# The last product's 43 late tiles in three reduced passes instead of plain fp32, with fewer tiles inside the search

### What does this kernel compute?

```python
z = leaky_relu(_lap_mul(A, x) @ W1 + b1, 0.1)
d2 = maximum(sq[:, None] + sq[None, :] - 2.0 * (z @ z.T), 0.0)
S = exp(-sqrt(d2 + 1e-10) / 2)
S = where(rank of the entry in its row < 4, S, 0.0)     # the four nearest rows
A2 = S + A
out = d[:, None] * (A2 @ (d[:, None] * x)) @ W2 + b2    # d = 1 / sqrt(row sum of A2)
return x + out
```

### What does the change do?

The search keeps 12 tiles of the last product between its blocks instead of 15, at other blocks. ACT makes the weights and roots of a group one block earlier, and GpSimd its totals. Of the 52 tiles then left, the first nine stay plain fp32, and 43 go through three passes: ACT makes the high parts, DVE the low parts, in the order of the blocks of the gather (25 tiles to 16 blocks), in the buffers that the sweeps used. The places at which the gathered sums enter move by up to three tiles.

```diff
-EARLY = 15
+EARLY = 12
...
-AFTER = dict(zip((9, 10, 11, 12, 13, 14, 15, 17, 18, 19, 21, 22, 24, 25, 26), EARLY_TILES))
+AFTER = dict(zip((9, 10, 11, 12, 13, 14, 16, 17, 19, 21, 22, 24), EARLY_TILES))
...
-NEAR_IN = {14: (0, 0), 20: (0, 1), 26: (0, 2), 32: (0, 3), 38: (1, 0), 44: (1, 1), 48: (1, 2)}
-FOLD_IN = 35
+PLAIN = len(KEPT[0]) + len(KEPT[1]) + RAW
+SPLIT_TILES = LATE[PLAIN:]
+def behind(n):
+    return (16 * n - 5) // 25
+NEAR_IN = {14: (0, 0), 20: (0, 1), 26: (0, 2), 33: (0, 3), 39: (1, 0), 45: (1, 1), 51: (1, 2)}
+FOLD_IN = 37
...
# ACT
+            def split_late(n):
+                h, t = SPLIT_TILES[n]
+                g, m = t // GROUP, sx_no[LAST + h, t // GROUP] - sx_swept
+                if n == 0:
+                    wait_done(act, LAST + LATE[0][0], LATE[0][1])
+                if n == 0 or SPLIT_TILES[n - 1] < (h, GROUP * g):
+                    act.wait_ge(gp, len(GP) * (settled_in(GROUP * g + GROUP - 1) + 1))
+                    if m >= 2:
+                        act.wait_ge(tile_done, NK * LAST + sx_last[m - 2])
+                    nc.scalar.copy(split_x[:, (sx_swept + m) % 2, :, 0, :], operand[0][:, GROUP * g:GROUP * (g + 1), :]
+                                   ).then_inc(sx_hi, 1)
+                wait_tile(act, LAST + h, t)
+                if n >= HI:
+                    wait_done(act, LAST + SPLIT_TILES[n - HI][0], SPLIT_TILES[n - HI][1])
+                nc.scalar.copy(hi[:, (hi_swept + n) % HI, :], loaded(LAST + h, t)).then_inc(hi_ready, 1)
...
+                if g >= 0 and k % GROUP == 1:
+                    weigh(g)
                 if g >= 0 and k % GROUP == 2:
-                    weigh(g)
-                if g >= 0 and k % GROUP == 3:
                     root(g)
...
# ACT and DVE, in the loop over the gathered blocks
             for k in range(NK):
+                while late < len(SPLIT_TILES) and behind(late) <= k:
+                    split_late(late)
+                    late += 1
...
# DVE, split_late(n)
+                nc.vector.tensor_tensor(lo[:, (lo_swept + n) % LO, :], loaded(LAST + h, t),
+                                        hi[:, (hi_swept + n) % HI, :].bitcast(F32), ALU.subtract).then_inc(lo_ready, 1)
...
# GpSimd
-            for k in range(ADD_FROM, NK):
-                add_squares(k)
+            for k in range(ADD_FROM - 1, NK):
+                if k >= ADD_FROM:
+                    add_squares(k)
                 g = k // GROUP - 1
-                if k % GROUP == 2:
+                if k % GROUP == 1 and g >= 0:
                     total(g)
...
# TensorE
+            def in_three(s, t):
+                ...
+                for w, tile in ((x_hi, tile_lo), (x_hi, tile_hi), (x_lo, tile_hi)):
+                    for b in range(4):
+                        ins = nc.tensor.matmul(ps[:, 4 * half + b, :], w, tile[:, b * BANK:(b + 1) * BANK],
+                                               start=False, stop=True, skip_group_check=True)
+                ins.then_inc(tile_done, 1)
...
-                whole(LAST + h, t)
+                if n < PLAIN:
+                    whole(LAST + h, t)
+                else:
+                    in_three(LAST + h, t)
```

More of the change, by code:

```diff
@@ L178 @@
 LOADED = [(0, t) for t in EARLY_TILES] + [(h, t) for h, t in LATE if t not in KEPT[h]]
-NEAR_IN = {14: (0, 0), 20: (0, 1), 26: (0, 2), 32: (0, 3), 38: (1, 0), 44: (1, 1), 48: (1, 2)}
-FOLD_IN = 35
+PLAIN = len(KEPT[0]) + len(KEPT[1]) + RAW
+SPLIT_TILES = LATE[PLAIN:]
+assert all(at_ not in [(h, t) for h in range(2) for t in KEPT[h]] for at_ in SPLIT_TILES)
+def behind(n):
+    return (16 * n - 5) // 25
+NEAR_IN = {14: (0, 0), 20: (0, 1), 26: (0, 2), 33: (0, 3), 39: (1, 0), 45: (1, 1), 51: (1, 2)}
+FOLD_IN = 37
 COPY_AFTER, FOLD_AFTER = 18, 20
@@ L261, in graph_layers @@
                 sx_end.append(NK * s + t + GROUP)
+    hi_swept, lo_swept, sx_swept = len(hi_tile), len(lo_tile), len(sx_end)
+    late_sx = []
+    for n, (h, t) in enumerate(SPLIT_TILES):
+        hi_no[LAST + h, t], lo_no[LAST + h, t] = hi_swept + n, lo_swept + n
+        if not late_sx or late_sx[-1] != (h, t // GROUP):
+            late_sx.append((h, t // GROUP))
+            sx_no[LAST + h, t // GROUP] = sx_swept + len(late_sx) - 1
+    sx_last = [[done_at[LAST + h, t] for h, t in SPLIT_TILES if (h, t // GROUP) == at_][-1] for at_ in late_sx]
     hi_end = [[u for n, u in enumerate(hi_tile) if n % HI == j][-1] for j in range(HI)]
@@ L545, in load_last @@
                 s_, t_ = last_before[s, t]
-                if s_ < LAST and t_ not in WHOLE[s_]:
+                if (s_, t_) in lo_no:
                     sp.wait_ge(lo_ready, lo_no[s_, t_] + 1)
@@ L899, in _ @@
                 root(g)
+            late = 0
             for k in range(NK):
+                while late < len(SPLIT_TILES) and behind(late) <= k:
+                    split_late(late)
+                    late += 1
                 if k == NK - 1:
@@ L1163, in epilogue, with split_late @@
                     yield from norm_stats(e, range(half * HK, (half + 1) * HK), v, when)
+            def split_late(n):
+                h, t = SPLIT_TILES[n]
+                m = sx_no[LAST + h, t // GROUP]
+                if n == 0:
+                    wait_done(dve, LAST + LATE[0][0], LATE[0][1])
+                if n == 0 or SPLIT_TILES[n - 1] < (h, t - t % GROUP):
+                    rows_ = slice(t - t % GROUP, t - t % GROUP + GROUP)
+                    dve.wait_ge(sx_hi, m + 1)
+                    nc.vector.tensor_tensor(split_x[:, m % 2, :, 1, :], operand[0][:, rows_, :],
+                                            split_x[:, m % 2, :, 0, :].bitcast(F32), ALU.subtract).then_inc(sx_lo, 1)
+                dve.wait_ge(hi_ready, hi_swept + n + 1)
+                if n >= LO:
+                    wait_done(dve, LAST + SPLIT_TILES[n - LO][0], SPLIT_TILES[n - LO][1])
+                nc.vector.tensor_tensor(lo[:, (lo_swept + n) % LO, :], loaded(LAST + h, t),
+                                        hi[:, (hi_swept + n) % HI, :].bitcast(F32), ALU.subtract).then_inc(lo_ready, 1)
             def fold_out(e, pieces):
@@ L1444, in whole @@
                                            start=(t == FIRST[half]), stop=True, skip_group_check=True)
+                ins.then_inc(tile_done, 1)
+            def in_three(s, t):
+                half, m = SWEEPS[s][1], sx_no[s, t // GROUP]
+                pe.wait_ge(sx_lo, m + 1)
+                pe.wait_ge(hi_ready, hi_no[s, t] + 1)
+                pe.wait_ge(lo_ready, lo_no[s, t] + 1)
+                x_hi, x_lo = split_x[:, m % 2, t % GROUP, 0, :], split_x[:, m % 2, t % GROUP, 1, :]
+                tile_hi, tile_lo = hi[:, hi_no[s, t] % HI, :], lo[:, lo_no[s, t] % LO, :]
+                for w, tile in ((x_hi, tile_lo), (x_hi, tile_hi), (x_lo, tile_hi)):
+                    for b in range(4):
+                        ins = nc.tensor.matmul(ps[:, 4 * half + b, :], w, tile[:, b * BANK:(b + 1) * BANK],
+                                               start=False, stop=True, skip_group_check=True)
                 ins.then_inc(tile_done, 1)
```

### What does the profiler show before the change?

The page is one execution under the profiler, slowest core; times in us unless marked ns, Lnnn a source line. Parts: engine busy times, 40 slices in busy tenths (PEclk is TensorE's granted clock), DMA queues, the critical chain, the costliest instruction groups (busy, mean ns, idle before and its releaser), DMA issues.

```text
span 1683.0 us, 19258 instructions
## 1 busy us (share of the span) xinstructions
PE 1603.7 (95%) x6570; PEld 1181.5 (70%) x6570; DVE 1344.7 (80%) x1151; ACT 1130.8 (67%) x1311; POOL 297.4 (18%) x262
## 2 busy tenths in 40 slices
PE   3699898999999999999999999999998999999998
PEld 3377676778878777877778687777786666654454
DVE  6788889878888888888888888888789999991122
ACT  7878877777867878877767667766565556552232
POOL 4000000000000000000000000000016555667775
PEclk9799999999999999999999999999999999999999
DMA  5499896989889898989889796988400332129996
GB/s 192 176 356 362 303 382 220 356 320 353 325 328 367 294 373 299 378 329 376 329 317 374 279 378 249 372 314 319 190 1 26 107 106 82 38 98 366 344 322 236
DMA packets 76332, 460.00 MB, mean 273 GB/s; under 512 B 9376, under 2 KB 19040, under 8 KB 22112
## 3 DMA queue, kind: packets, MB, share of 16 engines
q1 hardware_dynamic: 72160, 450.62, 72.4%
q0 software_dynamic: 4096, 8.40, 1.5%
HBM read 454.75 MB, written 4.19 MB: 273 GB/s over the span
## 4 chain that ended last, share of the span: by engine, by line
PE 75%; DVE 12%; ACT 6%; DMA 4%; issue 3%; ACTq 0%; SPq 0%; DVEq 0%
PE ps L1514 50%; PE ps L1442 13%; DVE lo L979 5%; DMA raw<-adj_t 3%; PE ps L1413 3%; PE ps L1415 2%; PE ps L1414 2%; PE ps L1375 2%; ACT hi L731 2%; DVE sm L1207 2%; DVE sm L1202 2%; PE ps L1417 1%; ACT operand L649 1%; DVE sq_wide L935 1%; ACT operand L758 1%
## 5 line engine op out<-in xcount | busy, mean ns | idle before, releaser
L979 DVE TENSOR_TENSOR lo<-raw,hi 128x2048 fp32r<-128x2048 f32 x345 | 789.0, 2290 | 145.8 <-PE ps L1514 106.8
L1514 PE MATMUL ps<-hi,split_x 128*128 128x512 f32 x2896 | 720.5, 391 | 0.0
L1514 PEld LDWEIGHTS ps<-hi,split_x 128*128 128x128 f32 x2896 | 545.1, 188 | 118.6
L731 ACT CAST hi<-raw 128x2048 fp32r<-128x2048 f32 x230 | 437.8, 1913 | 160.1 <-DMA raw<-adj_t 143.2
L1514 PE MATMUL ps<-lo,split_x 128*128 128x512 f32 x1448 | 407.2, 403 | 23.0 <-DVE lo L979 21.7
L1514 PEld LDWEIGHTS ps<-lo,split_x 128*128 128x128 f32 x1448 | 259.3, 188 | 113.6 <-issue 49.6
L728 ACT ACTIVATE hi<-raw 128x2048 fp32r<-128x2048 f32 x123 | 235.6, 1917 | 68.1 <-DMA raw<-adj 34.6
L1322 POOL TENSOR_TENSOR res<-res,bias_last 128x2048 f32<-128x2048 f32 x2 | 9.2, 4614 | 1178.5 <-DVE neg_sq L1250 1178.5
L1442 PE MATMUL ps<-raw,operand 128*128 128x512 f32 x472 | 206.3, 592 | 0.0
L1442 PEld LDWEIGHTS ps<-raw,operand 128*128 128x128 f32 x472 | 89.1, 190 | 103.7 <-issue 102.4
L1358 POOL DMA_INDIRECT operand<-rows,sm x128 | 122.0, 953 | 41.2 <-issue 37.2
(11 more groups left out here) (215 smaller groups left out, 1420.1 us busy)
## 6 DMA issues: line engine op xcount, KB each, us to landing
raw<-adj_t SPq DMA_DIRECT2D x354, 1024.0 KB, 5.4
raw<-adj SPq DMA_DIRECT2D x64, 1024.0 KB, 5.1
kept<-adj_t SPq DMA_DIRECT2D x5, 1024.0 KB, 9.7
operand<-rows,sm POOLq DMA_INDIRECT x128, 4.8
rows<-operand SPq DMA_DIRECT2D x7, 256.0 KB, 5.7
out<-res SPq DMA_DIRECT2D x7, 256.0 KB, 8.0
rows<-operand SPq DMA_DIRECT2D x1, 192.0 KB, 2.1
out<-res SPq DMA_DIRECT2D x1, 192.0 KB, 2.1
```

Of the source, the lines that this page charges most:

```text
L731: nc.scalar.copy(hi[:, n % HI, :], tile).then_inc(hi_ready, 1)
L979: nc.vector.tensor_tensor(lo[:, n % LO, :], loaded(s, t), hi[:, n_hi % HI, :].bitcast(F32), ALU.subtract).then_inc(lo_ready, 1)
L1514: ins = nc.tensor.matmul(ps[:, 4 * half + b, :], w, tile[:, b * BANK:(b + 1) * BANK], start=(t == 0 and j == 0), stop=True, skip_group_che ...
```

### How fast was the old version?

| what | value |
|---|---|
| median of three runs | 1683.69 us |
| the profiled execution, its own time | 1684.8 us |
| its span | 1683.0 us |
| TensorE, DVE, ACT, GpSimd busy | 95%, 80%, 67%, 18% |
| HBM read | 454.75 MB, 273 GB/s over the span |

### Did it help?

Slower: a run takes 3.2% more time than it did.

The change makes the kernel slower: a median of 1738.42 us (1734.12 to 1742.05, four runs) against 1683.11 us of the kernel before on the same chip, ratio 1.032, 95% interval 1.0298 to 1.0342. The profiled execution has a span of 1740.0 us, 57.0 us more than the 1683.0 of before.

A forecast was written before the change was run, and what follows sets the result against it. The last gather was taken to set the end. Closing two DVE gaps gave 4.6 us and slack behind that gather up to 2.7: a gain of 4.6 to 7.3, taken as 6, so 1677.7 us, range 1672 to 1685.

The forecast's parts named there:

- I expect no slowing: GpSimd's gathers beside the new 2.3 us DVE subtractions: claimed to keep 0.94 us each, 160 us for all.
- the strongest way to the slow side: Long subtractions or fuller DMA queues slow the gathers by 8%, 13 us, giving 1691 us; slower at all had chance 0.15.
- The two gaps of DVE before its reciprocals: DVE's waits for ACT's square root in blocks 26 and 30: 2.13 + 2.50 = 4.6 us, claimed to close.
- slack behind the last gather: Kernel end: last gather, landing and scaling give 1675.1, its sum ran at 1677.83; up to 2.7 us claimed gain.
- sweep pace: TensorE's three-pass late tiles: 60 us / 22 = 2.73 us each as in the sweeps, 117 us for 43.

### Why was the prediction wrong?

The forecast was a gain of 6 us, to 1677.7 us. The kernel took 1738.42 us, 55 us more than before.

**The main cause.** The 43 new low parts are DVE subtractions with two inputs from SBUF, 2.29 us each, and they run beside GpSimd's 128 gathers. A gather that starts while such an instruction runs is held until it ends, and itself ends 0.82 us behind it. 43 gathers started inside one and took 2.45 us in place of 0.94, so 1.5 us more each and 65 us in all. The gathers stretched from 159.7 to 224.6 us, and they set the end. Three runs show it. With one-input maxima of the same length in place of the subtractions, the changed kernel took 1680.46 us, 58 us less (1693.61 us where the small scratch of the maxima lay between the large buffers; the 13 us were lost ahead of the search). With 43 useless two-input subtractions added to the kernel before, and nothing else, that kernel took 1739.98 us in its one execution. With 43 one-input maxima added instead, the gathers kept 951 ns. So it is not DVE's being busy, nor the casts of ACT, nor fuller load queues.

The Trainium skill has this under "SBUF — State Buffer", section "Who interferes with whom": a DVE instruction with two SBUF inputs contends with a GpSimd instruction that reads SBUF, since the second input comes through the read interface that both share. The traces agree: the instructions on DVE with one SBUF input (the index searches of 4.42 us, the maxima) or with the other from PSUM (the last additions, 0.35 us) held no gather; only the first gather of each kernel, which starts in an index search, took about 1.17 us, in all eight traces alike. Another sentence of that page, in "SBUF: two separate sides", says that whichever starts first gets the pair for its whole instruction. Here the measurement differs on GpSimd's side: a subtraction started 0.12 us into a gather, ran its usual 2.29 us, and the gather its usual 0.94; another, that started 0.04 us into one, did the same. Only at the very start did a gather delay DVE. In the kernel before:

```profile
1646.50 0.48 DVE L1186 TENSOR_TENSOR operand<-operand 128x256 f32<-128x256 f32 x1 [7.02 <-ACT operand L798]
...
1646.52 0.95 POOL L1358 DMA_INDIRECT operand<-rows,sm  x1 [0.30 <-issue]
```

Here the two start within 0.02 us, the gather is not held, and the addition takes 0.48 us in place of 0.43.

**The step that failed.** The forecast said that "a gather that overlapped a DVE addition took 0.94 us, as the others, so I expect no slowing". The two lines behind it were a gather at 1669.02 and an addition at 1669.17. That gather had started 0.15 us ahead of the addition, so it was never in the case that mattered. The trace of before had the other case too. Its timelines of DVE and GpSimd:

```profile
1628.38 0.43 DVE L1186 TENSOR_TENSOR operand<-operand 128x256 f32<-128x256 f32 x1 [0.73 <-ACT operand L798]
...
1628.45 1.18 POOL L1358 DMA_INDIRECT operand<-rows,sm  x1 [0.30 <-issue]
```

Here the gather starts 0.07 us after the addition and takes 1.18 us: to the addition's end at 1628.81, and 0.82 us on. Four such gathers took over 1.05 us in the kernel before, 0.7 us above the usual together, because its two-input instructions behind the search last 0.43 and 0.29 us. The new ones are five times as long and hold a gather for up to 2.1 us.

**The size of the risk.** The forecast did name long subtractions as the strongest way to the slow side, but priced it at 8%, 13 us, without a row. The gathers stretched by 64.9 / 159.7 = 41%. The price could have been had from the line above: 43 instructions of 2.29 us, a gather every 1.25 us, so nearly always one that starts inside and waits for one to two microseconds, some 65 us in all (an estimate from these rows).

**What held.** The two gaps of DVE before its reciprocals closed, and the first gather started at 1503.3 (forecast 1504.7, before 1509.3). The forecast had up to 2.7 us of slack behind the last gather; 1.9 us of it were seen (12.1 us from its start to the end, before 14.0). In the changed kernel the gathers and what follows them set the end, as the forecast said. With one-input maxima the time was 1680.46 us, inside the forecast range; it was the hold that carried it out. That range was not reached in the way forecast, though: the span then ended 16.3 us after the last gather's start, since TensorE was still at its late tiles.

**Off in size.** TensorE was taken at its sweep pace of 2.73 us a late tile, 117 us for 43. With one-input maxima in place of the subtractions its 43 three-pass tiles ran from 1517.8 us to 1667.1, so 149.3 us with the small products that enter between them. With the maxima cut to 64 columns, so that DVE had almost nothing to do for the low parts, the matmuls of the 43 tiles took 137.5 us from first to last in place of 149.0, but the kernel took 1680.05 us, since the last gather then set the end. The loads filled the DMA engines in both (388 and 398 GB/s between 1540 and 1560 us, shares of 1.01 and 1.02); whether they or ACT's casts account for what is left was not told apart.

**The other parts.** With the 12 early tiles and the earlier weights alone, in plain fp32, the kernel took 1688.05 us, 0.38% more than before: TensorE then has three more late tiles of 3.43 us. The three passes were needed to cash in the earlier gathers, and their subtractions undid it.

### What carries over to other kernels?

Before work is put on DVE beside a run of GpSimd gathers, look at each instruction's inputs: two from SBUF hold every gather that starts in them until they end, while one from SBUF, or a second from PSUM, cost the gathers nothing here. An overlap in a trace proves nothing by itself; sort the events by which of the two started first, and look at the longest ones, since the rare case in the trace of before is the common case after the change. A chain that is short of being critical by a few microseconds, as the gathers were, has to be priced with its own rival, from a row.

### What did the runs show of the hardware that was not expected?

A gather is held at its start and nowhere else: 0.81 to 0.82 us remain behind the end of the DVE instruction that holds it, and one that is 0.04 us old when a subtraction starts is untouched (0.95 us). Where a gather starts less than 0.04 us behind such an instruction, either can go first: in the kernel before, a gather that started 0.02 us behind an addition ran free, and the addition took 0.05 us longer. Between two subtractions without a gap a gather did not always get in: one was held through both, 5.26 us.

A 64-byte scratch placed between the low buffers and everything behind them made the kernel 1693.61 us, and the same scratch behind all buffers 1680.46 us. The two ran on different chips, where the kernel before took 1682.28 and 1684.93 us. The loss lay in the sweeps, ahead of any use of the scratch: the search began at 1235.6 us in the one and at 1222.8 in the other. A second kernel with the scratch in the first place began its search at 1232.7. What in the shifted addresses costs it was not tried, and the start moves by itself too, between 1221.8 and 1230.5 us in kernels without the shift; but an added buffer belongs behind the others, or the experiment measures its place.
